# Reordering the attention stage of a one-core decoder layer: outputs, two normalisations, transposes and the router's first products

### What does this kernel compute?

```python
x = x + mamba(layernorm(x), ...)                       # selective scan, d_inner 1024, 16 states
q, k, v = layernorm(x) @ Wq + bq, ctx @ Wk + bk, ctx @ Wv + bv   # 16 heads of 32
attn = softmax(q @ k.T / sqrt(32)); x = x + (attn @ v) @ Wo + bo
xi = layernorm(x)
rh = gelu(xi @ rW1 + rb1)                              # the router: 512 -> 1024 -> 4
probs = softmax(rh @ rW2 + rb2); weights, experts = top_k(probs, 2)
x = x + sum(weight * (gelu(xi @ We1[e] + be1[e]) @ We2[e] + be2[e]))
```

### Which lines change?

Four moves, on the lists of VectorE, ScalarE and TensorE; no operation is added or left out.

- The outputs (two VectorE operations) that stood at the head of slot 5 go to the end of slot 4, behind the inverses of the sums. The outputs of the other slots stay.
- The first half of the first normalisation goes ahead of slot 6's first maximum.
- The transposes of the second normalisation's first half go from slot 9 to slot 10 on TensorE and ScalarE, those of its second half from ahead of slot 10's second scores to behind them, and their copy on ScalarE to slot 11.
- The router's product 0 goes from slot 10 to slot 11, and product 1 from ahead of slot 11's second scores to behind the value products of that slot, next to product 0. VectorE reads both one place later.

```diff
 VectorE
+                if among(a, B) and sl == 6:
+                    normalise(a, 0, 0)
                 if among(s, STEPS):
                     negative_max(s, 0)
-                if combine and sl != 9:
+                if combine and sl not in (5, 9):
                     outputs(J)
...
-                    if sl == 6:
-                        normalise(a, 0, 0)
...
-                    if sl in (11, 13, 14, 15):
-                        hidden(c, {11: 0, 13: 3, 14: 5, 15: 7}[sl])
+                    if sl in (12, 13, 14, 15):
+                        hidden(c, {12: 1, 13: 3, 14: 5, 15: 7}[sl])
...
                     if sl != 8:
                         inverse_sums(J, 1)
+                    if sl == 4:
+                        outputs(J)
...
-                        hidden(c, {11: 1, 12: 2, 13: 4, 14: 6}[sl])
+                        hidden(c, {11: 0, 12: 2, 13: 4, 14: 6}[sl])
 ScalarE
                 if sl == 10 and among(c, B):
+                    turned_norm(c, 1, 0)
+                if sl == 11 and among(c, B):
                     turned_norm(c, 1, 1)
...
-                if sl == 9 and among(c, B):
-                    turned_norm(c, 1, 0)
 TensorE, ahead of the second scores of a slot
                     if sl == 10:
-                        turn_norm(c, 1, 1)
-                    if 11 <= sl < 15:
-                        hidden(c, {11: 1, 12: 2, 13: 4, 14: 6}[sl])
+                        turn_norm(c, 1, 0)
+                    if 12 <= sl < 15:
+                        hidden(c, {12: 2, 13: 4, 14: 6}[sl])
                 if among(s, STEPS):
                     scores(s, 1)
...
-                    if sl == 9:
-                        turn_norm(c, 1, 0)
-                    if sl in (10, 12, 13, 14):
-                        hidden(c, {10: 0, 12: 3, 13: 5, 14: 7}[sl])
+                    if sl == 10:
+                        turn_norm(c, 1, 1)
+                    if sl == 11:
+                        hidden(c, 0)
+                        hidden(c, 1)
+                    if sl in (12, 13, 14):
+                        hidden(c, {12: 3, 13: 5, 14: 7}[sl])
                 if sl == 9 and among(a, B):
                     queries(a, 3)
```

### What does the profiler show before the change?

How to read it: one execution, slowest core, us unless ns; L and a number is a source line. 1 busy time by engine, 2 the same in 40 slices (tenths; PEclk the granted TensorE clock), 3 DMA queues, 4 the chain that set the end, 5 groups by cost and what they waited for, 6 DMA issues and landing times. The chain is left out here.

```text
span 2524.3 us, 39402 instructions
## 1 busy us (share of the span) xinstructions
PE 2371.5 (94%) x14296; PEld 1965.9 (78%) x14296; DVE 1461.9 (58%) x2060; ACT 1232.0 (49%) x2663; POOL 1412.6 (56%) x1023
## 2 busy tenths in 40 slices
PE   6999899999999999879999999898999999999997
PEld 5867578899888986547667766765889999999996
DVE  7904599999999994446666766663532232212322
ACT  4335288878788863325444454442533333323332
POOL 2413389999999993355566566662170170007586
PEclk9999999999999999989999999999999999999999
DMA  4326777667776674465545645631540040002323
GB/s 114 113 65 207 244 239 216 186 199 210 204 206 187 205 212 121 128 154 126 126 112 135 142 118 126 155 94 55 181 151 30 33 163 20 31 17 100 106 78 108
DMA packets 233848, 341.93 MB, mean 135 GB/s; under 512 B 35199, under 2 KB 161799, under 8 KB 232661
## 3 DMA queue, kind: packets, MB, share of 16 engines
q1 hardware_dynamic: 214981, 286.22, 40.3%
q0 software_dynamic: 14624, 50.40, 6.3%
q10 hardware_dynamic: 4080, 3.18, 0.5%
HBM read 212.08 MB, written 127.65 MB: 135 GB/s over the span
## 5 line engine op out<-in xcount | busy, mean ns | idle before, releaser
L994 DVE TENSOR_TENSOR_SCAN s_h<-s_decay,s_ub 128x928 f32<-128x928 f32 x256 | 528.1, 2081 | 10.3 <-PE s_ub L1026 3.0
L1039 PE MATMUL s_yps<-s_hc,identity 128*128 128x224 f32 x1764 | 379.1, 355 | 13.8 <-POOL s_hc L851 13.8
L2268 DVE TENSOR_TENSOR e_hl<-e_ps,e_hh 128x256 fp32r<-128x256 f32 x256 | 108.0, 424 | 485.5 <-ACT e_ps L2345 483.2
L910 ACT ACTIVATE s_decay<-s_dt,s_A 128x224 f32<-128x224 f32 x1024 | 388.1, 472 | 0.0
L1385 DVE TENSOR_REDUCE t_nmax<-t_ps 112x1 fp32r<-112x752 f32 x256 | 240.3, 939 | 232.2 <-PE t_ps L1711 232.0
L2344 ACT ACTIVATE e_hh<-e_ps,e_b 128x256 fp32r<-128x256 f32 x256 | 121.8, 476 | 483.8 <-PE e_ps L2381 483.3
L1342 POOL TENSOR_TENSOR t_part<-t_pT 125x672 f32<-125x672 f32 x128 | 206.8, 1616 | 260.6 <-ACT t_pT L1616 257.9
L1039 PEld LDWEIGHTS s_yps<-s_hc,identity 128*128 128x128 f32 x1764 | 316.3, 191 | 16.1 <-POOL s_hc L851 15.3
L1616 ACT ACTIVATE t_pT<-t_ps 125x448 f32<-125x448 f32 x384 | 180.9, 545 | 253.3 <-PE t_ps L1737 253.1
L851 POOL TENSOR_TENSOR s_hc<-s_h,carry 128x896 f32<-128x896 f32 x128 | 247.3, 1944 | 29.6 <-DVE s_h L994 20.6
L851 POOL TENSOR_TENSOR s_hc<-s_h,s_Cc 128x896 f32<-128x896 f32 x128 | 247.0, 1944 | 22.3 <-DVE s_h L994 20.0
(11 more groups left out here) (266 smaller groups left out, 5178.6 us busy)
## 6 DMA issues: line engine op xcount, KB each, us to landing
s_ut<-ut_d SPq DMA_DIRECT2D x192, 128.0 KB, 3.3
carry<-in_L_ffn_We POOLq DMA_DIRECT2D x24, 1024.0 KB, 5.8
t_k<-kh_d SPq DMA_DIRECT2D x64, 375.0 KB, 6.4
xs_d<-s_zero SPq DMA_DIRECT2D x30, 512.0 KB, 3.6
ut_d<-a_x SPq DMA_DIRECT2D x31, 448.0 KB, 5.5
kh_d<-s_kh SPq DMA_DIRECT2D x32, 375.0 KB, 2.9
kl_d<-s_kl SPq DMA_DIRECT2D x32, 375.0 KB, 3.0
v_d<-s_v SPq DMA_DIRECT2D x48, 250.0 KB
```

The costliest lines, as they stand in the source:

```text
L910: ins = nc.scalar.activation(decay[:, u % 2, :, n, 2:SLOT], dts[:, u % 2].rearrange("p (s t) -> p s t", s=NSEG), ACT.Exp, scale=A[:, u % C ...
L994: nc.vector.tensor_tensor_scan(h[:, k].rearrange("p n t -> p (n t)"), decay[:, u % 2, k].rearrange("p n t -> p (n t)"), ub[:, s % 2, AT:AT ...
L1039: ins = nc.tensor.matmul(yps[:, u % 2, 0:L], ident[:], hc[:, u % 2, :, n], start=(n == 0), stop=(n == ITEMS - 1))
```

### What were the times without the change?

| what | value |
|---|---|
| time, median of 3 runs | 2529.48 us (2523.59 to 2535.98) |
| time of the profiled execution | 2525.96 us |
| its span | 2524.3 us |
| TensorE busy (matmul) | 2371.5 us, 94% |
| VectorE busy | 1461.9 us, 58% |
| GpSimd busy | 1412.6 us, 56% |
| ScalarE busy | 1232.0 us, 49% |
| scores L1711, TensorE | 187.8 us in 512 matmuls |
| maxima L1385, VectorE | 240.3 us in 256 reductions |

### What happened to the run time?

Run time went up by 0.79%.

The changed kernel takes 2547.89 us, the median of 6 runs (2543.52 to 2553.11), against 2530.57 us of the kernel before in the same comparison (2523.59 to 2535.98, 6 runs). The ratio is 1.0079, with a 95% interval of 1.0061 to 1.0097: about 17 us slower. The profiled execution has a span of 2541.9 us against 2524.3, and the same 39,402 instructions.

What follows compares the result with a forecast made beforehand. TensorE was taken to set the time in most slots, but to stand behind VectorE in slots 9 to 11. A loss of 12.3 us less 3.2 us gained made 9 us more, 2538 us, range 2525 to 2548.

Steps and rivals of the forecast that it cites:

- The outputs moved from slot 5 to slot 4 gain 0.4 us a batch: Slot 5: the output projection, idle 0.72 us, starts earlier; 0.4 us gained in each of 8 batches, 3 us.
- The first normalisation, moved ahead of a maximum, brings nothing: First normalisation: it moves into idle time of VectorE and its transposes do not wait for it; gain nothing.
- The last queries wait in slot 9 in place of the transposes: Slot 9: the 0.78 us wait stays, now for VectorE's low part of queries 2; TensorE gains nothing.
- The router's products behind the scores cost one to two products: Slots 10 and 11: TensorE waits with products 0 and 1 still to do; 2.05 us a batch, 12.3 us.
- Six batches pay, the others nothing: Slots 10 and 11: the 2.05 us loss was counted in each of the 6 batches with a full loop.
- The way to the other side: Slots 9 to 11: VectorE's output operation shrinks from 1.73 us, shortening the chain; about 2524 us, chance of faster 0.08.

### Why the prediction named the right side and half the size

The prediction was 2538 us, about 9 us slower, and it held a change within half a percent the most likely; the kernel became 17 us slower, 0.79%. The main cause of the measured outcome is the place that was named. In each batch the attention stage has 16 slots, one for each head, and in slots 9 to 11 TensorE stands behind VectorE; the change puts the router's first two products behind the scores that wait for VectorE. With that move alone the kernel took 2551.33 us against 2525.95 us before (ratio 1.0097), as much as the whole change within the intervals.

Point by point:

- *The outputs moved from slot 5 to slot 4 gain 0.4 us a batch.* Right: slots 0 to 7 went from 42.91 to 42.51 us. In the time it is too small to see: with this move and the first normalisation alone the ratio was 0.9999 (0.9977 to 1.002).
- *The first normalisation, moved ahead of a maximum, brings nothing.* Nothing contradicts it: VectorE idles 0.76 us behind it, ahead of the maximum, in batch 3 of the profile after.
- *The last queries wait in slot 9 in place of the transposes.* Right: the wait of 0.78 us became one of 1.13 us for the low queries.
- *The router's products behind the scores cost one to two products, 1.5 in the mean, 2.05 us in 6 batches, 12.3 us in all.* This is the step that failed: the term was too small. In the traces slots 8 to 12 lost 4.46 us in the mean of batches 2 to 6, 3.84 us in batch 1 and 2.28 us in batch 7, 28.4 us in all, of which the rest of the stage gave 5.4 us back. The order alone costs two products and not one and a half: with the clock held by idle products in TensorE's waits, slots 8 to 12 took 30.46 us in each of five batches, against 27.55 to 27.69 us in the three of these batches that ran at full clock before, 2.8 us more. The 0.52 us for which VectorE idled ahead of slot 11's first maximum, read for this step, was no room for a product: it stood in batch 3, where product 0 had taken 2.88 us, most of it at a clock of 0.50, and in batches 4 to 6, at full clock, VectorE did not idle there.
- *What the step left out: the clock.* It had no term in the sum. TensorE's waits in slots 9 to 11 of batch 3 grew from 2.4 to 4.6 us, and from behind the third of them the granted clock was 0.50 for about 7 us; over slots 8 to 12 its mean was 0.85 to 0.90 in all five batches, where it had been 1.00 in three and 0.94 in two. The value products of batch 3 took 4.49 us and not 2.48. Idle products in the waits kept the clock at 1.00 and took 2.2 us off slots 8 to 12 of each of five batches in the mean, 10.6 and 10.9 us off the traced stage in two pairs of traces. That is shown for the traces only: on one chip the change took 2545.23 us and the change with idle products 2544.84 us, so the share of the clock in the time stays open.
- *Six batches pay, the others nothing.* Too few: seven lost time in slots 8 to 12. In batch 1 the clock there fell from 1.00 to 0.89; in batch 7, the last of the loop, it was low already (0.81, and 0.76 after).
- *The way to the other side: an output operation on VectorE in slot 9 that shrinks from 1.73 us, and a shorter chain with it.* It did not shrink: 1.74 us in batches 2 to 6. Nor would the chain have been shorter: in batch 4 of the kernel before it took 0.34 us, but the normalisation behind it then took 1.86 us and not 0.96, and slots 8 to 12 took 27.69 us, no less than the 27.55 and 27.62 us of batches 5 and 6 with the long one. In slot 13 it was otherwise. There the output operation shrank from 2.67 to 0.64 us in batch 2 and from 2.31 to 0.64 us in batch 3, and slots 13 to 15 gained 3.66 and 1.68 us; in batch 2 the clock, 0.90 before, had fallen there as well. In batches 4 to 6, where the operation had been short before (0.34 us), nothing was gained. This gain was not forecast. With the 0.4 us of slots 0 to 7 it is the reason why 4.5 us lost in slots 8 to 12 became 3.0 us a batch, and it is luck that it brought the time nearer to the forecast.

The Trainium skill, "TensorE: Matmul & The Clock Gate", section "What's actually happening", says that the clock's default is the lower level and that activity lifts it. The trace agrees: the granted clock was 0.50 behind the waits and 1.00 where they were filled.

### What carries over to other kernels?

When work is moved in one engine's list to fill or avoid a wait, look at which engine the next meeting point waits for. Work that stands ahead of such a wait and fits into it costs little; behind it, it can cost its whole length. Here two products of 1.37 us each had filled TensorE's time up to the scores, and behind the scores they came to cost 2.8 us a batch at full clock. Where a move lengthens TensorE's waits, look at the granted clock of the stretch behind them as well as at the idle time, since the busy rows there grow too; but let the times decide what that is worth.

### What did the runs show of the hardware?

The granted clock fell without any long pause: in batch 3 after the change no single wait of TensorE in slots 9 to 11 is longer than 1.84 us. Idle products that left some 0.7 us of idle time in slots 8 to 12 kept it at 1.00 in ten of ten batches. The lengths of the waits alone do not settle it: in the kernel before, batches 2 and 3 and batches 5 and 6 had the same three waits in slots 9 to 11 (0.78, 1.02 to 1.03 and 0.60 to 0.61 us), and the clock fell in the first two and stayed at 1.00 in the others.

VectorE's output operation, whose operands all lie in on-chip memory outside PSUM, takes long when it begins together with a GpSimd addition or during one, and ends just behind it. GpSimd's timeline of the kernel before, slot 9 of batch 3:

```profile
1333.53 1.62 POOL L1342 TENSOR_TENSOR t_part<-t_pT 125x672 f32<-125x672 f32 x1 [3.51 <-ACT t_pT L1616]
```

The output operation (1.73 us, from 1333.55) begins 0.02 us after it and ends at 1335.28, 0.13 us behind the addition's end; where no addition runs beside it, it takes 0.34 us. In slot 13 of batch 3 the pair is 1353.95 to 1356.26 on VectorE and 1353.64 to 1356.13 on GpSimd. In slot 13 of batch 2 it began 0.04 us ahead of the addition (1264.51 against 1264.55) and took 2.67 us all the same. After the change the GpSimd additions of slot 13 of batch 3 run at 1355.84 to 1358.36, and the output operation, from 1357.86, takes 0.64 us.

In slot 9 of batch 4 before, the output operation began 0.12 us ahead of the addition and was short, and the normalisation behind it was stretched in its place:

```profile
1420.99 0.34 DVE L1528 TENSOR_SCALAR t_oT<-t_rinv,t_bvc 128x224 f32<-128x224 f32 x1
1421.25 1.86 DVE L1425 TENSOR_SCALAR t_xn<-t_xb,t_mv,t_rstd 112x512 f32<-112x512 f32 x1
1421.11 1.71 POOL L1342 TENSOR_TENSOR t_part<-t_pT 125x672 f32<-125x672 f32 x1 [3.64 <-ACT t_pT L1616]
```

The Trainium skill, "SBUF — State Buffer", section "Who interferes with whom", says that the two engines share a pair of ports, that `tensor_scalar`, the kind of the output operation and of the normalisation, can run in a mode of VectorE that takes both of its port pairs, and that in such a mode whoever issues first holds the shared pair for the whole instruction while the other waits. The trace agrees in the rows of batches 3 and 4: whichever VectorE operation began behind the addition ended 0.13 to 0.29 us after it, and the one that began 0.12 us ahead of it kept its 0.34 us, while the addition took 1.71 us and not 1.62. The start of 0.04 us ahead in batch 2 does not decide by itself which engine came first, and that these operations ran in that mode is not shown by a run.
